# A graph layer on TensorE: products of picks ahead of the segment sums in every step of layer 1

## The diff under test

In TensorE's program for a step of layer 1 the call of `pick_rows` moves from the end of the step to its beginning. The segment sums of the two groups before (in even steps) and the node products (in steps that have them) now follow the step's products. Nothing else is touched: VectorE, ScalarE, GpSimd, the DMA queues and the plan are as before.

```diff
             def steps1(i, u, c, before):
 
+                pick_rows(S1, PRODUCTS.get(i * UNROLL + u, ()), ps_picked)
                 if u % 2 == 0:
                     for back in (2, 1):
                         if is_group(i, u - back):
...
                 if before is not None and u == 0:
                     pe.wait_ge(S1["staged"], before[0] + 1)
                     to_nodes(S1, staged, before)
-                pick_rows(S1, PRODUCTS.get(i * UNROLL + u, ()), ps_picked)
-
```

## The computation

```python
# layer 0
tmp = concatenate([x[dst], x[src], edge_attr_32], axis=1)
msg = relu(tmp @ W1 + b1) @ W2 + b2
x = layernorm(x + segment_sum(msg, dst, 12500))
# layer 1
m = relu(x[src] + edge_attr_48)
x = layernorm(x + (1.0 + eps[0]) * x + segment_sum(m, dst, 12500))
```

## Baseline

| | |
|---|---|
| time, median of 3 | 4232.41 us (4227.96 to 4232.42) |
| profiled execution, span | 4179.9 us |
| TensorE busy | 3719.5 us, 89% |
| GpSimd busy | 2550.7 us, 61% |
| VectorE busy | 2153.2 us, 52% |
| layer 1, 2600 to 3400 us: groups of edges | 167 in 800 us, 9.6 us for two steps |
| the same stretch: TensorE idle before the segment sums | 52.2 us |
| TensorE granted clock, 3000 to 3200 us | 0.96 |

### Its profile

One profiled execution on the slowest core, in us unless ns is written; L12 is line 12 of the kernel. 1 busy time (PEld: TensorE's weight loads), 2 busy tenths in 40 slices (PEclk: granted clock), 3 DMA queues, 4 the chain that ended last, 5 costly groups with the idle time before them and its releaser, 6 DMA issues.

```text
span 4179.9 us, 58888 instructions
## 1 busy us (share of the span) xinstructions
PE 3719.5 (89%) x21330; PEld 2937.4 (70%) x21330; DVE 2153.2 (52%) x4308; ACT 661.6 (16%) x1275; POOL 2550.7 (61%) x2692
## 2 busy tenths in 40 slices
PE   5798998889998998999998898988888898889998
PEld 3576676667776776777776777777777777767777
DVE  2343433433443433434445666666666666666665
ACT  1222222212222222222221000000000000001111
POOL 5666666666666666656653666666666666666664
PEclk7698989989899998889997999999999999999988
DMA  5222222222222222222221222222222222222221
GB/s 104 33 36 34 34 34 36 34 34 36 34 34 36 34 36 33 35 33 37 41 36 35 48 49 49 46 49 48 48 49 48 49 49 46 49 49 47 52 54 43
DMA packets 408203, 178.79 MB, mean 43 GB/s; under 512 B 279084, under 2 KB 407074, under 8 KB 407810
## 3 DMA queue, kind: packets, MB, share of 16 engines
q0 software_dynamic: 86016, 66.23, 11.6%
q1 hardware_dynamic: 319778, 108.26, 11.2%
q10 hardware_dynamic: 2114, 0.49, 0.1%
HBM read 169.74 MB, written 5.00 MB: 42 GB/s over the span
## 4 chain that ended last, share of the span: by engine, by line
PE 41%; another core or an unknown queue 23%; DVE 19%; issue 13%; POOL 2%; DVEq 1%; DMA 1%; ACT 0%; SPq 0%; POOLq 0%
PE ps_t L869 9%; PE ps_h L869 8%; PE ps_early L869 7%; DVE picked L1087 6%; PE ps_out L776 5%; PE ps_as L768 4%; PE ps_h L827 4%; DVE at_place L1078 4%; DVE edge L997 3%; PE ps_t L794 2%; POOL edge L554 2%; PE ps_nodes L879 2%; DVE acc L1011 2%; DVE pre L1111 1%
## 5 line engine op out<-in xcount | busy, mean ns | idle before, releaser
L554 POOL DMA_INDIRECT edge<-x,resid_sb x1430 | 1357.5, 949 | 863.4 <-issue 402.8
L554 POOL DMA_INDIRECT edge<-x_dram,resid_sb x1258 | 1193.0, 948 | 743.0 <-issue 378.9
L869 PE MATMUL ps_t<-x_parts,at_place 125*128 125x480 f32 x3040 | 768.1, 404 | 47.1 <-issue 45.7
L869 PE MATMUL ps_h<-x_parts,at_place 125*128 125x480 f32 x3080 | 757.5, 400 | 33.2 <-issue 27.1
L869 PE MATMUL ps_early<-x_parts,at_place 125*128 125x480 f32 x2680 | 733.9, 422 | 48.3 <-DVE edge L997 31.2
L1078 DVE TENSOR_TENSOR at_place<-place_row,ps_out 125x1280 fp32r<-125x1280 f32 x440 | 651.7, 1481 | 168.4 <-remote 150.8
L869 PEld LDWEIGHTS ps_t<-x_parts,at_place 125*128 125x128 f32 x3040 | 593.5, 199 | 177.7 <-issue 81.9
L869 PEld LDWEIGHTS ps_h<-x_parts,at_place 125*128 125x128 f32 x3080 | 605.3, 199 | 147.7 <-issue 42.6
L869 PEld LDWEIGHTS ps_early<-x_parts,at_place 125*128 125x128 f32 x2680 | 519.9, 196 | 251.7 <-issue 136.2
L1033 DVE COPY w_edge<-ps_as 48x128 f32<-48x128 f32 x391 | 112.5, 288 | 831.0 <-remote 752.0
L768 PE MATMUL ps_as<-edge,msg 128*48 128x48 f32 x6256 | 355.2, 219 | 165.6 <-ACT msg L696 74.5
(11 more groups left out here) (64 smaller groups left out, 1662.1 us busy)
## 6 DMA issues: line engine op xcount, KB each, us to landing
e_sb<-e SPq DMA_DIRECT2D x196, 192.0 KB
place_row<-rows_dram SPq DMA_DIRECT2D x440, 62.5 KB
edge<-e SPq DMA_DIRECT2D x196, 128.0 KB
edge<-x,resid_sb POOLq DMA_INDIRECT x1430
edge<-x_dram,resid_sb POOLq DMA_INDIRECT x1258
x_win<-xT SPq DMA_DIRECT2D x391, 9.0 KB
acc<-xT SPq DMA_DIRECT2D x10, 234.4 KB
feats<-x SPq DMA_DIRECT2D x10, 234.4 KB
```

The costliest lines, as they stand in the source:

```text
L554: pool.indirect_dma_start(out=cols, out_offset=None, in_=rows_of, in_offset=bass.IndirectOffsetOnAxis(ap=index, axis=0)).then_inc(done, 16)
L869: last = nc.tensor.matmul(banks[q % len(banks)], lhsT=at_place[:, q % PLACED, c, :], rhs=x1_parts[:, c, part, :], start=(c == 0 and part = ...
```

## Measured

New time over old: 1.0107, so slower.

| | before | after |
|---|---|---|
| time, median | 4232.41 us | 4275.26 us (4267.65 to 4282.07) |
| ratio to before, 95% interval | | 1.0107 (1.0089 to 1.0125) |
| profiled execution, span | 4179.9 us | 4274.5 us |
| TensorE busy | 3719.5 us | 3729.8 us |
| VectorE busy | 2153.2 us | 2152.5 us |

The change costs 43 us between the medians; the ratio over all runs is 1.0107, a loss of 1.07%. The two spans differ by more than that because the profiled execution of before ran some 50 us under the timed ones; the ratio of the timed runs is the size of the effect, and the traces are used to see where it sits. No engine has more work: what grew is idle time.

What follows compares the result with a forecast made beforehand. The prediction took layer 1 as bound by TensorE and VectorE, two chains tied by semaphores, with VectorE's stops holding up TensorE. Sixty stops at 0.5 us more each gave +30 us, hence 4262 us, range 4170 to 4345.

Steps and rivals of the forecast that it cites:

- The change moves no work: Layer 1: work stays the same; segment sums and the accumulation waiting for them come one step's products, about 3.6 us, later.
- VectorE stands by itself: VectorE in layer 1: idles 290.5 us in 1300 before accumulations with sums long done; waits only 44.8 us for sums.
- the stop that the prediction takes as its example: VectorE in layer 1: one stand of 6.7 us before an accumulation whose sums were taken as long done.
- The margin of the places: Places wanted by TensorE's products in layer 1: margin falls from roughly 4 us to between 0 and 3.
- About 60 stops in the layer: VectorE stops in layer 1's 1870 us: each costs TensorE 2.4 us instead of 1.9, 60 x 0.5 = +30 us.
- The sum's 1.9 us: TensorE's cost per VectorE stop before the change, from message waits at the segment sums: 58.8 us / 31.
- VectorE arrives early: Layer 1 after the change: VectorE's stop overlaps its wait, partly paying back the narrower margin; estimate 2.4 us per stop.
- The other side: Layer 1: places keep enough margin, message waits vanish, 85 us saved, about 4148 us; chance of over 0.2% faster 0.34.

## Looking back

### Why the prediction was right, and where it was off

**Main cause.** Moving the segment sums behind the step's products delays VectorE's accumulation, and behind that accumulation, in VectorE's program, stand the places (the one-hot matrices that VectorE makes by comparison) that TensorE's products need about two steps later. TensorE then waits for places: 199.6 us in 73 waits between 2500 and 4150 us, where it had waited 0.9 us. Two runs show that this is the cause: with TensorE's new order kept and the places found one step earlier the ratio to the kernel before is 1.0004, and with VectorE doing the selection and the places ahead of the accumulation it is 0.996, with 0.5 us of waits for places. The changed kernel stands at 1.0107.

- *The change moves no work, only the tie between sums and accumulation.* Right: TensorE's and VectorE's busy times differ by 0.3% or less, and with the sums alone put back in front the time was 0.9987 of before. The node products behind the step's products cost nothing.
- *VectorE stands by itself, 290.5 us in 1300, before accumulations whose sums are long done, and rarely waits for the sums.* Misread. The trace keeps the time of every semaphore update. In the stop that the prediction takes as its example the two sums are recorded as ended at 3043.03 and 3043.25 us, but their semaphore was counted up at 3049.91 and 3051.39, and the accumulations began at 3050.10 and 3051.58. All 107 such stops between 2500 and 4150 us ended with an update of this semaphore, over 1.5 us after the sum that was the last to be recorded as ended. So VectorE was waiting for TensorE's signal, 375.5 + 50.8 = 426.3 us before the change and 376.6 + 171.2 = 547.8 us after it. The chain from the accumulation to the places stays as the prediction has it; what starts it is a late signal of TensorE, and not a VectorE that stands by itself.
- *The margin of the places shrinks from about 4 us to between 0 and 3 us, and VectorE's lateness reaches TensorE there instead of at the messages.* Right in direction; the margin itself was not measured. The message waits (67.0 us, 36 times) vanished and waits for places appeared.
- *About 60 stops in the layer, each costing TensorE 2.4 us instead of 1.9 us, so +30 us.* The right side and too small: +43 us (4275.26 against a predicted 4262). This term was mis-sized in its parts. A wait for places took 2.7 us (199.6 / 73) against 1.9 us for a message wait (67.0 / 36), and there were twice as many of them, probably because not only a stop but any lateness of VectorE now arrives at TensorE. The sum's 1.9 us was also too high for what it was applied to: it comes from 31 waits in 1300 us, some 45 in the layer, and was set against 60 stops. On the other side idle time of TensorE without a named cause, which the sum left out, fell from 100.9 to 23.8 us. The net was 0.18 us of TensorE's idle time an edge group, by traces that differ by more than the timed runs. The sum also left out the clock: after a wait of 4.39 us the granted clock was 0.57 over the next 4 us, and eight products took 3.32 us instead of 1.8 us.
- *VectorE arrives early and its stop overlaps the wait, which pays part back.* Hardly. VectorE's unnamed idle time ahead of the accumulation stayed at 376.6 us (375.5 before), and its named waits for the sums, 171.2 us against 50.8, came on top; only the 64.3 us of unnamed idle time ahead of the selection went. In all its waits for TensorE at these two places, named and unnamed, grew from 503 to 548 us.
- *The other side: message waits simply vanish, worth 85 us.* The alternative failed at its price, not only at its condition. When the kernel before was run with VectorE's picks ahead of its accumulation, the message waits fell from 67.0 to 1.0 us and the ratio was 0.9999. When both orders were changed and neither places nor messages were waited for, the ratio was 0.996, a gain of 0.4% (medians 4212.1 and 4225.49 us). The idle time was mostly there again under another name: TensorE's total before products and sums was 59.5 + 52.3 + 47.3 = 159.1 us in that run, 149.5 us with VectorE's order alone changed and 170.7 us in the kernel before.

Why TensorE's signals come late stays open. Taking VectorE's register loads out of layer 1 left the stops at 373.8 us (375.5 before) and the old order's time at 0.9999. The signals come in bursts: in the stop above no semaphore update of TensorE is recorded between 3044.28 and 3049.91 us, and then five updates for products recorded as ended up to 3047.78 came between 3051.44 and 3051.69. The products' own recorded ends are spread over more than 3 us, so it looks as if the signals were held back and not only the work. The Trainium skill's page "Perfetto Trace Analysis", in its section on the Tensor Engine instruction, says that the end of a matmul in the profile is estimated from its size and that the semaphore follows only once PSUM acknowledges the write. The trace agrees that the signal is a thing apart from the recorded end: it came 6.9 us after it for the first of these sums.

### What to carry to other kernels

Moving work later in one engine's program also delays everything that stands behind its consumer in the consumer's program: follow each semaphore to the other engine and read what comes after the waiting instruction there, up to the next thing your engine needs. Where a plan sets work ahead by a fixed number of steps, a change of order inside a step eats from that margin; give the margin back (one step earlier, one more buffer) or put the waiting instruction last, and judge both together. Price the removal of a wait by what would hold the engine next, not by the wait's length. And before calling an engine's idle time its own, look when the semaphore was counted up that its next instruction waits for: here the recorded end of the matmul was up to several microseconds too early to go by (6.9 us in the case above).

### What was not expected of the hardware

- Removing nearly all message waits in the old order (67.0 to 1.0 us) changed the time by nothing measurable (0.9999, 0.9984 to 1.0014).
- The register loads on VectorE, one in four groups, cost nothing in the old order (0.9999). In the new order taking them out brought the ratio from 1.0107 to 1.0051 (each against its own runs of the kernel before), although TensorE's waits for places fell only from 199.6 to 179.6 us.
- TensorE's signals can come microseconds after the recorded end of the matmul: VectorE stood some 375 us in 1650 before accumulations whose sums were recorded as done (107 times, 8.7 us at most), with or without register loads, until the sums' semaphore was counted up. In one such stop, from 3043.4 to 3050.1 us in the kernel before, TensorE too was busy for only 0.97 and 1.03 us in the two stretches of 2 us from 3048 to 3052, and its granted clock then fell to 0.50.
